# Bounds over 128 rows, collections in groups of four, and unit 0's outer product on VectorE

**Profile.** The page is one execution under the profiler, slowest core; times in us unless marked ns, Lnnn a source line. Parts: engine busy times, 40 slices in busy tenths (PEclk is TensorE's granted clock), DMA queues, the critical chain, the costliest instruction groups (busy, mean ns, idle before and its releaser), DMA issues.

```text
span 105.7 us, 1884 instructions; the slowest of 8 cores (102.2 to 105.7 us)
## 1 busy us (share of the span) xinstructions
PE 93.2 (88%) x659; PEld 68.4 (65%) x659; DVE 71.1 (67%) x229; ACT 38.1 (36%) x107; POOL 42.0 (40%) x69
## 2 busy tenths in 40 slices
PE   6960669999998999999999879998899999999961
PEld 2430358988886898978888548765556767567420
DVE  5130220677879788887667794688999895578781
ACT  5001101125243453343423753353149892242200
POOL 3000031000049000000003359999999997376630
PEclk9999655599999999999999999999999999999999
DMA  3998999200000000000000000000000000000001
GB/s 73 122 58 195 271 325 333 85 0 6 3 0 0 0 3 0 0 6 0 0 0 0 0 0 6 0 0 3 0 0 6 3 0 0 0 6 0 0 0 50
DMA packets 2305, 4.11 MB, mean 39 GB/s; under 512 B 276, under 2 KB 1444, under 8 KB 2296
## 3 DMA queue, kind: packets, MB, share of 16 engines
q1 hardware_dynamic: 1728, 3.41, 10.8%
q10 hardware_dynamic: 568, 0.58, 5.0%
HBM read 3.86 MB, written 0.13 MB: 38 GB/s over the span
## 4 chain that ended last, share of the span: by engine, by line
PE 62%; DMA 12%; POOL 11%; DVE 8%; issue 3%; SPq 2%; DVEq 0%; POOLq 0%
PE bank L279 60%; DMA W<-w 12%; POOL E L248 7%; DVE V L904 2%; DVE ES L695 2%; SPq L261 2%; POOL XQ L1121 1%; PE bank L411 1%; POOL HI L254 1%; DVE WXG L621 1%; DVE HI L254 1%; POOL XD L1127 1%; POOL root_y L1137 1%; SPq L265 0%; DVE inv L827 0%
## 5 line engine op out<-in xcount | busy, mean ns | idle before, releaser
L904 DVE TENSOR_TENSOR_SCAN V<-bank,HI 128x128 f32<-128x128 f32 x64 | 22.4, 402 | 7.5 <-PE bank L279 7.5
L254 POOL TENSOR_TENSOR HI<-V,CR 128x256 f32<-128x256 f32 x30 | 22.4, 772 | 4.9 <-DVE V L904 4.9
L279 PE MATMUL bank<-TRI,E 128*128 128x128 f32 x128 | 18.5, 288 | 0.6 <-POOL E L248 0.6
L279 PEld LDWEIGHTS bank<-TRI,E 128*128 128x128 f32 x128 | 15.6, 191 | 4.0 <-issue 2.4
L969 ACT ACTIVATE HI<-bank 128x512 f32<-128x512 f32 x16 | 9.6, 597 | 19.5 <-PE bank L279 19.2
L279 PE MATMUL bank<-Y,BITS 48*128 48x512 bf16 x32 | 9.8, 382 | 0.1
L279 PE MATMUL bank<-XC,W 128*128 128x128 f32 x44 | 9.6, 301 | 0.0
L1135 POOL TENSOR_SCALAR root_of<-mv 128x1 f32<-128x1 f32 x2 | 0.5, 226 | 22.5 <-DVE mv L785 22.4
L279 PE MATMUL bank<-RI,L 68*128 68x256 f32 x32 | 8.7, 394 | 0.0
L695 DVE TENSOR_REDUCE ES<-bank 128x64 f32<-128x256 f32 x16 | 6.8, 425 | 2.8 <-PE bank L279 2.6
L279 PE MATMUL bank<-idle 128*128 128x512 bf16 x21 | 7.4, 496 | 1.0 <-DVE idle L626 1.0
(11 more groups left out here) (156 smaller groups left out, 169.9 us busy)
## 6 DMA issues: line engine op xcount, KB each, us to landing
ROWS<-rows SPq DMA_DIRECT2D x1, 912.0 KB, 9.9
W<-w SPq DMA_DIRECT2D x2, 256.0 KB, 6.7
W<-w SPq DMA_DIRECT2D x1, 512.0 KB, 10.4
W<-w SPq DMA_DIRECT2D x1, 384.0 KB, 11.3
W<-w SPq DMA_DIRECT2D x1, 320.0 KB, 9.8
W<-w SPq DMA_DIRECT2D x1, 192.0 KB, 12.8
W<-w SPq DMA_DIRECT2D x1, 160.0 KB, 9.8
RI<-ind ACTq DMA_DIRECT2D x1, 136.0 KB
```

The costliest lines, as they stand in the source:

```text
L254: return e.tensor_tensor(HI[:, u, own].rearrange("p (g t) -> p g t", g=groups), V[:, u % NV, own].rearrange("p (g t) -> p g t", g=groups), ...
L279: return nc.tensor.matmul(o, a, b, start=start, stop=stop, **k)
L904: x = nc.vector.tensor_tensor_scan(V[:, u % NV, gs], bank[u % NBANKS][:, gs], HI[:, u, gs], 0.0, ALU.max, ALU.min)
```

**Timings so far.**

- time, median of 2 runs: 107.97 us (107.23 to 108.71)
- the profiled execution's own time: 107.44 us
- its span, first to last instruction, slowest core: 105.7 us (cores 102.2 to 105.7)
- PE (TensorE matmuls) busy: 93.2 us, 88% of the span
- DVE (VectorE) busy: 71.1 us, 67%
- POOL (GpSimd) busy: 42.0 us, 40%
- ACT (ScalarE) busy: 38.1 us, 36%
- mean granted TensorE clock of the cores: 0.931 to 0.957

**Task.**

```python
xc = silu(conv(x @ W_in.T + t_emb) + b_conv)
xn = (xc - mu) / sqrt(var + 1e-5) * ln_g + ln_b
Bm, Cm, dt = split(xn @ W_xproj.T, 3)          # 16 states each
dt = tanh(dt @ W_dt.T + b_dt) * 0.01
Ad = 1.0 + dt * (-tanh(A_log))
Bd = Bm * minimum(norm(xn), 1.0)
def step(h, inputs):                           # 128 steps, h is 16 states x 256 channels
    ad, bd, xt, ct = inputs
    h = clip(h * ad[:, :, None] + bd[:, :, None] * xt[:, None, :], -10.0, 10.0)
    return h, einsum('bd,bdh->bh', ct, h)
y = ys + D * xn
x = x + (y * silu(gate)) @ W_out.T
```

**Modification.** Five edits. Y3 gets 128 rows, with rows 48 to 127 set to zero once, so that both bounds contract over 128 rows (the rows of `bound_sel` there are zero too). Unit 0's outer product goes from GpSimd to VectorE, still in two halves with a signal each, and unit 1's from VectorE to GpSimd in one piece. lower(0) is issued right after upper(0) and project(1), ahead of rows_of_bc(0) and upper(1). The collections are issued four units at a time: units 0 to 3 behind unit 7, 4 to 7 behind unit 11, 8 to 11 behind unit 15, and 12 to 15 at the end as before. The waits on the outer products follow.

```diff
@@ -92,7 +92,7 @@
         BITS = sb("BITS", [P, 2 * P + P], BF16)
         SMALL = sb("SMALL", [NST, 2 * DI + DI + S + P])
         W16 = sb("W16", [NST, DI + NST])
-        bound_sel = BITS[0:IROWS, 0:2 * P].rearrange("p (s m) -> p s m", s=2)
+        bound_sel = BITS[:, 0:2 * P].rearrange("p (s m) -> p s m", s=2)
         ident_bf = BITS[:, 2 * P:]
         cond_rows = SMALL[0:TAPS + 1, 0:B * DI].rearrange("p (b c) -> p b c", b=B)
         conv_rows = SMALL[0:TAPS + 1, B * DI:B * DI + DI]
@@ -171,7 +171,7 @@
         p1 = sb("p1", [IROWS, B, S], BF16)
         rest = sb("rest", [IROWS, B, S])
         p2 = sb("p2", [IROWS, B, S], BF16)
-        Y3 = sb("Y3", [IROWS, B, S], BF16)
+        Y3 = sb("Y3", [P, B, S], BF16)
         at = sb("at", [P, B, NST])
         BT = sb("BT", [P, B, NST])
         CT = sb("CT", [P, B, NST])
@@ -227,7 +227,7 @@
 
             if u >= ACT_UNITS:
                 return "act"
-            return "dve" if u in (1, 2, 8, 9, 10) else "pool"
+            return "dve" if u in (0, 2, 8, 9, 10) else "pool"
 
         E_ORDER = {k: [u for u in range(UNITS) if e_engine(u) == k] for k in ("act", "pool", "dve")}
 
@@ -236,9 +236,9 @@
             if k == "act":
                 eng.wait_ge(s["e_act_ready"], NST)
             elif k == "pool":
-                eng.wait_ge(s["e_pool_ready"], E_ORDER[k].index(u) + 2)
+                eng.wait_ge(s["e_pool_ready"], E_ORDER[k].index(u) + 1)
             else:
-                eng.wait_ge(s["e_dve_ready"], E_ORDER[k].index(u) + 1)
+                eng.wait_ge(s["e_dve_ready"], E_ORDER[k].index(u) + 2)
 
         def outer(e, u, first=0, groups=GU):
 
@@ -489,7 +489,7 @@
                 nc.tensor.transpose(bank[4 + b][:, 384:384 + NST], inv[0:NST, b, :], ident[0:NST, 0:NST]).then_inc(s["inv_turned"], 1)
 
             def bounds(u, side):
-                return bound_sel[:, side, :], Y3[:, u // UPB, :].rearrange("p (o t) -> p o t", o=1).broadcast_to((IROWS, GU, S))
+                return bound_sel[:, side, :], Y3[:, u // UPB, :].rearrange("p (o t) -> p o t", o=1).broadcast_to((P, GU, S))
 
             def upper(u):
 
@@ -504,7 +504,7 @@
                     pe.wait_ge(s["tri_ready"], u // UPB + 1)
                 for g in range(GU):
                     if u == 0 and g == 0:
-                        pe.wait_ge(s["e_pool_ready"], 1)
+                        pe.wait_ge(s["e_dve_ready"], 1)
                     elif u == 0 and g == GU // 2:
                         wait_e(pe, u)
                     mm(bank[k][:, g * S:(g + 1) * S], E[:, u, g * P:(g + 1) * P], TRI[:, u // UPB, :], g == 0, False)
@@ -593,21 +593,25 @@
             turn_convolved(1)
             gate(1)
 
-            side = {0: lambda: (rows_of_bc(0), project(1)), 1: lambda: (weights_everywhere(0), linear_part(0)),
+            side = {0: lambda: rows_of_bc(0), 1: lambda: (weights_everywhere(0), linear_part(0)),
                     4: lambda: (skip_part(0), add_linear(0), turn_decay(1)), 5: lambda: turn_products(1), 6: lambda: rows_of_bc(1),
                     7: lambda: (weights_everywhere(1), linear_part(1)), 10: lambda: (skip_part(1), add_linear(1))}
             for u in range(UNITS):
                 upper(u)
-                if u >= 1:
+                if u >= 2:
                     lower(u - 1)
+                if u == 0:
+                    project(1)
+                    lower(0)
                 if u in side:
                     side[u]()
-                if u >= 4:
-                    collect(u - 4)
+                if u >= GU and u % GU == GU - 1:
+                    for w_unit in range(u - 2 * GU + 1, u - GU + 1):
+                        collect(w_unit)
             lower(UNITS - 1)
             for c in range(OC):
                 project_out(0, c)
-            for u in range(UNITS - 4, UNITS):
+            for u in range(UNITS - GU, UNITS):
                 collect(u)
             for c in range(OC):
                 project_out(B - 1, c)
@@ -849,7 +853,8 @@
 
             def all_parts(b):
                 v.wait_ge(s["p2_ready"], b + 1)
-                stt(Y3[:, b, :], p2[:, b, :], NM3, rest[:, b, :], ALU.mult, ALU.add).then_inc(s["y3_ready"], 1)
+                v.wait_ge(s["zeroed"], 2)
+                stt(Y3[0:IROWS, b, :], p2[:, b, :], NM3, rest[:, b, :], ALU.mult, ALU.add).then_inc(s["y3_ready"], 1)
 
             def input_weights(b):
 
@@ -877,7 +882,11 @@
                     if u == UPB:
                         v.wait_ge(s["bt_ready"], B)
                         v.wait_ge(s["xn_ready"], B)
-                    outer(nc.vector, u).then_inc(s["e_dve_ready"], 1)
+                    if u == 0:
+                        for first in (0, GU // 2):
+                            outer(nc.vector, u, first, GU // 2).then_inc(s["e_dve_ready"], 1)
+                    else:
+                        outer(nc.vector, u).then_inc(s["e_dve_ready"], 1)
 
             def causal(b):
                 v.wait_ge(s["mt_product"], b + 1)
@@ -1103,6 +1112,7 @@
             nc.gpsimd.memset(L[KROW:LROWS], 1.0).then_inc(s["l_ones"], 1)
             pool.wait_ge(s["l_ones"], 2)
             nc.gpsimd.memset(zero[:], 0.0).then_inc(s["zeroed"], 1)
+            nc.gpsimd.memset(Y3[:], 0.0).then_inc(s["zeroed"], 1)
             nc.gpsimd.memset(X1[:, :, 0:PAD], 0.0).then_inc(s["x1_padded"], 1)
             pool.wait_ge(s["ind_loaded"], 16)
             for b in range(B):
@@ -1148,8 +1158,7 @@
             capped_norm(0)
             pool.wait_ge(s["bt_ready"], 1)
             pool.wait_ge(s["xn_ready"], 1)
-            for first in (0, GU // 2):
-                outer(nc.gpsimd, 0, first, GU // 2).then_inc(s["e_pool_ready"], 1)
+            outer(nc.gpsimd, E_ORDER["pool"][0]).then_inc(s["e_pool_ready"], 1)
             for c in range(OC):
                 reorder(0, c)
             skip(0)
```

**Outcome.** Change in run time: -3.2%.

| | before | after |
|---|---|---|
| time, median | 107.78 us (107.23 to 108.71) | 104.46 us (103.48 to 105.22) |
| span of the profiled execution, slowest core | 105.7 us | 102.1 us |
| PE busy | 93.2 us | 87.4 us |
| DVE busy | 71.1 us | 72.6 us |
| POOL, ACT busy | 42.0, 38.1 us | 42.0, 37.9 us |

The ratio is 0.9676, 95% interval 0.9626 to 0.9726: 3.2% faster. The before of this table is timed anew beside the changed kernel. The time is inside the predicted range, near its lower end; 2.2 us of gain were forecast and 3.3 came.

A forecast was written before the change was run, and what follows sets the result against it. TensorE was taken to bound the kernel from the first batch row's fourth unit to the last. Gains of 1.3 us from unit 8 on and 0.9 before make 2.2, from nearer 107.7 than 108: 105.4 us, range 104.2 to 107.1.

The forecast's parts named there:

- The height of the bounds: Bounds on TensorE: a contraction as tall as its neighbours' lets weights load beneath the stream, giving back 0.1 us a unit.
- The collections: Collections on TensorE: a group of four takes about 1.0 us instead of 1.44, saving some 0.11 us a unit.
- the wait of 0.74 us for GpSimd's first weighting: TensorE's wait before the first collection: disappears with collect(0) moved behind unit 7.
- Units 8 to 15: Unit 8 to the end: about 0.2 x 8 = 1.6 us gained, less some 0.3 waiting for unit 10's outer product on VectorE.
- Before unit 8: Before unit 8: VectorE, busy 80 to 90%, makes TensorE give back most of its saving; this part gains 0.9 us.
- Unit 0's part: Start: outer product about 0.6 us and first scan 1.9 us earlier; causal product waits for TensorE, only about 0.5 lasts.
- The tail: From the last scans on: unchanged.
- The way to the slower side: Bounds gain nothing, collections delay lower bounds up to 0.64 us, unit 1's outer product is late: 108.5 us; slower: 0.08.

**Why the prediction was right, and where its terms were off.**

The main cause of the outcome is that TensorE changes the shape of its tiles less often, and that its collections no longer wait. Before, every unit (one of the sixteen pieces of a core's recurrence) went from 128-row products with the triangle TRI to the 48-row bounds, to collections over 32 columns, and back. After, a unit mostly has one shape throughout: it takes 1.32 us, where it took 1.62 with only the collections grouped and the bounds at 48 rows, and 1.98 before, with a collection in each unit. Of the 3.24 us that the stretch from the first batch row's BT to the end lost, putting the collections back behind each unit returned 1.55, putting the bounds back to 48 rows returned 1.15, and undoing the edits of unit 0 returned 0.24. Alone, the height saved 1.47, the groups 0.98 and unit 0's edits 0.30; that is 2.75, and the other 0.49 comes only of having them together.

By stage of that stretch (medians of eight cores, us), what each part returned when it alone was undone:

| undone | to unit 8's TRI products | from there to unit 15's | from there to the end |
|---|---|---|---|
| all of it | 1.54 | 1.69 | 0.02 |
| the groups | 0.81 | 0.82 | -0.09 |
| the height | 0.11 | 1.02 | 0.02 |
| unit 0's edits | 0.22 | 0.01 | 0.00 |

The height acts late, where TensorE is the limit; half of what the groups are worth comes before unit 8. When the groups are undone, TensorE again waits for GpSimd ahead of the first collection, now 1.32 us. How much of that half is this wait and how much the change of shapes, no run separates.

**The height of the bounds: the right sign, mis-sized.** The prediction gave it 0.1 us a unit, for a weight load that hides beneath the bounds' stream. That load does hide: it begins 0.21 us ahead of the TRI products with 128-row bounds, and together with them with 48-row bounds. But it is only one of the joints. Where no collection stands beside the bounds the gain is 0.30: the TRI products go from 1.09 to 0.89 and the bounds from 0.53 to 0.43. Both the way in and the way out had a price. With a collection behind every unit it is only 0.1. That it is the difference in height, and not the 48, was shown with 64-row bounds and nothing else changed, which took 1.98 us a unit and 0.9995 (0.9949 to 1.0041) of the time of before. The streams themselves cost the same at any height: two bounds were busy 0.60 us with 48 rows and 0.59 with 128. The Trainium skill says in TensorEngine Tiling (Array Packing), Key Properties: "Changing tiling mode (not just tile) drains the TensorE". The traces agree in that, beside bounds of another height, the next weight load waits for its own product's turn. They don't show the mode itself. The price in this kernel is 0.1 us on the way into the bounds (the TRI products from 1.09 to 0.99 when that way alone was freed) and 0.2 us on the way out into 128-row products (the bounds from 0.53 to 0.43, the TRI products behind them from 0.99 to 0.89).

**The collections: right.** A group was forecast at 1.0 us and took 1.01; the wait of 0.74 us for GpSimd's first weighting went away, as said. What the prediction didn't see is that the savings need each other: height and groups together saved 3.00 us, not 1.47 + 0.98. In the tile shapes this shows from unit 12 to 15, where only with the collections out of the way do bounds and TRI products stand side by side: 5.9 us before, 5.6 with the height alone, 4.9 with the groups alone, 4.1 with both. But from unit 8 to 12 the waits for VectorE take as much back (9.2 us with both, 8.4 with the height alone), so that what is left over at the end was won before unit 8, where both saved 1.32 us together and 0.70 as the sum of each alone. There, with the groups alone, TensorE ran into the second batch row's CT (its output weights) on VectorE, which started 15.88 us behind the first row's BT, and waited 1.35 us. With the height beside them CT started at 15.13, with unit 0's edits at 14.91.

**Units 8 to 15: 1.3 us forecast, 1.70 measured.** The distance from unit 8's TRI products to unit 15's fell from 14.94 to 13.24 us. The per-unit gain was larger than the forecast 0.2, but TensorE then waited 0.92 and 0.30 us for VectorE's outer products of units 9 and 10, where 0.3 in all was forecast for unit 10. So nothing was gained from unit 8 to 12 (9.0 us before, 9.2 after), and all of it from unit 12 to 15 (5.9 and 4.1). Part of that is work moved: the collections that stood between these units now stand behind unit 15, where TensorE no longer sets the pace.

**Before unit 8: 0.9 us forecast, 1.54 measured.** This is the term that was furthest off. The reading that VectorE takes back much of what TensorE saves there was right: unit 5 started 2.15 us earlier, the second batch row's CT only 1.23, and TensorE stood 1.17 us for it. What was underrated is what is left. The forecast is near the sum of what each part saves there alone (0.50, 0.20 and 0.31 us for the height, the groups and unit 0's edits); the rest comes of having them together. Unit 0's part was the small one: the first scan came 1.42 us earlier, not 1.9, the causal product 0.73, and 0.24 to 0.30 us lasted to the end, where the prediction let 0.5 last.

**The tail: nearly as said.** From unit 15's TRI products to the end it was 6.90 us both before and after. But TensorE no longer bounds it, as it did before. The chain that ended last stays on TensorE from 84.4 to 90.8 us and then on VectorE's scans to 97.5; before, it was on TensorE until 98.5 us.

```profile
90.83 2.69 DVE L913 TENSOR_TENSOR_SCAN V<-bank,HI 128x128 f32<-128x128 f32 x8 [1.16 <-PE bank L279]
...
93.62 3.88 DVE L913 TENSOR_TENSOR_SCAN V<-bank,HI 128x128 f32<-128x128 f32 x12
...
95.93 0.61 PE L279 MATMUL bank<-Z,W 128*128 128x128 f32 x4
```

VectorE scans the last three units without a gap, while TensorE is already at the output product of the first batch row.

**The way to the slower side** was to be bounds that gain nothing and collections that hold up the next lower bound. The first didn't show. The second did in part: the group behind unit 11 (88.19 to 89.20 us) stands ahead of that unit's lower bound, VectorE's scans stood 1.16 us for TensorE until 90.83, and from there on they were the limit. What it would save to put that group elsewhere was not tried. The group behind unit 15 held up nothing: it ended at 95.70 us, and VectorE was still on the scans of unit 14. Unit 1's outer product on GpSimd was done 1.4 us before its TRI products. The real danger was another one. With the groups alone the kernel took 111.51 us, 1.0307 (1.0168 to 1.0446) of before, although most cores were 0.98 us faster: on one core the granted clock fell from 2.4 to 1.2 GHz behind an idle stretch of 1.35 us and stayed there for over 15 us. With the height alone two cores had a shorter fall of this kind, behind a wait of 1.32 us for GpSimd. With both, and with either together with unit 0's edits, the traces have no fall from 65 to 95 us, though with the height and unit 0's edits all eight cores had the same wait of 1.32 us. That is one profiled execution of each, and the shorter fall may have stayed out by chance. With the groups alone a core was at a mean clock of 0.871 to 0.874 in every execution; in the changed kernel none was under 0.923 in any. Which of the waits brings the clock down, and why in the one kernel and not in the other, stays open.

**What to carry to other kernels.**

Read TensorE's program as a sequence of tile shapes, and count the changes of shape between neighbours from start to start in the timeline: two bounds took as long with 48 rows as with 128 (0.60 and 0.59 us), so padding the operands with zero rows cost TensorE nothing, while each change of shape cost 0.1 to 0.2 us here. Put the matmuls that must keep another shape into groups; the two measures together gave more than their sum. Then look at what stands behind a group: here VectorE waited for a bound that came after one. Putting that bound ahead of the group is the next thing to try; no run here did.

Judge an edit on a stretch of the trace as well as on the time. The stretch was equal to 0.06 us between cores whose clock stayed full and told edits of 0.3 us apart, where the time was moved by 3% by one core with half the clock.

**What the runs showed of the hardware.**

- Bounds over 64 rows cost what 48 rows cost in every joint (1.98 us a unit in both); 128 rows, like the neighbours, save 0.1 us a unit between collections and 0.30 without them.
- With 128-row bounds the next weights began to load 0.11 us (the bounds') and 0.21 us (the TRI products') ahead of their products; with 48-row bounds each load began with its own product.
- Eight collection records over 32 columns take 0.35 us between products of other shapes, and thirty-two in a row 1.01 us: 0.22 us for each further unit.
- The granted clock went to half in the middle of a busy kernel behind idle stretches of TensorE of 1.32 us (two cores, only the height changed) and 1.35 us (two cores, only the collections grouped), and didn't come back for over 15 us of full work on one of them. The other six cores of each kernel had the same wait and kept their clock, and so did all eight with the height and unit 0's edits, behind a wait of 1.32 us.
